# Gate logits of a graph-attention and mixture-of-experts kernel: twelve f16 products on split operands instead of f32 products

### What is the reference?

```python
def _L0_ffn_ref(x, Wg, bg, W1, b1, W2, b2):
    logits = x @ Wg + bg                      # (tokens, 256) @ (256, 8)
    w, idx = jax.lax.top_k(logits, K)         # K = 2
    w = jax.nn.softmax(w, axis=-1)
    h = jax.nn.silu(jnp.einsum('bsh,ehf->ebsf', x, W1) + b1[:, None, None, :])
    y = jnp.einsum('ebsf,efh->ebsh', h, W2) + b2[:, None, None, :]
    comb = jnp.einsum('bske,bsk->ebs', jax.nn.one_hot(idx, E, dtype=x.dtype), w)
    return jnp.einsum('ebsh,ebs->bsh', y, comb)
...
    x = x + _L0_gnn_ref(_layernorm(x, axis=-1), adj, ...)   # attention over each graph's edges
    x = x + _L0_ffn_ref(_layernorm(x, axis=-1), ...)
```

### What was edited?

The transposed norm is kept in SBUF as two f16 halves: ScalarE writes the high half in place of the f32 copy, and VectorE writes the low half, the PSUM value less the high half. VectorE does this in each tick between `mask` and `join`. The gate weights, times 256, are split in the same way once at the start, and `gate_logits` makes three f16 products for each of its four f32 ones. `copy_logits` also scales by 1/256. TensorE's waits on the copy become waits on the low half.

```diff
-        xnT = [arena(KT * N).rearrange("p (k n) -> p k n", k=KT) for _ in range(2)]
+        xnT = [arena(KT * N, F16).rearrange("p (q k n) -> p q k n", q=2, k=KT) for _ in range(2)]
...
-                    nc_act(xnT[g.slot(2)], xnT_ps, ACT.Copy).then_inc(xnT_copied, 1)
+                    nc_act(xnT[g.slot(2)][:, 0, :, :], xnT_ps, ACT.Copy).then_inc(xnT_hi_ready, 1)
...
+                v.tensor_scalar(wg_parts[:, 0, :, :], wg_sb[:, :, :], WSCALE, None, ALU.mult).then_inc(wg_steps, 1)
+                dve.wait_ge(wg_steps, 1)
+                v.scalar_tensor_tensor(out=wg_parts[:, 1, :, :], in0=wg_sb[:, :, :], scalar=WSCALE,
+                                       in1=wg_parts[:, 0, :, :], op0=ALU.mult, op1=ALU.subtract).then_inc(wg_steps, 1)
...
+            def xnT_low(g):
+                if g.within(GRAPHS):
+                    dve.wait_ge(xnT_hi_ready, g.i + 1)
+                    v.tensor_tensor(xnT[g.slot(2)][:, 1, :, :], xnT_ps, xnT[g.slot(2)][:, 0, :, :], ALU.subtract)\
+                        .then_inc(xnT_lo_ready, 1)
...
-                    v.tensor_tensor(lg[:, c:c + RB, :], lg_ps, bg_sb[:, :, :], ALU.add).then_inc(logits_copied, 1)
+                    v.scalar_tensor_tensor(out=lg[:, c:c + RB, :], in0=lg_ps, scalar=1.0 / WSCALE, in1=bg_sb[:, :, :],
+                                           op0=ALU.mult, op1=ALU.add).then_inc(logits_copied, 1)
...
                 mask(k.back(1))
                 go_on(choice)
+                xnT_low(k.back(8))
                 join(k.back(3))
...
-                        pe.wait_ge(xnT_copied, g.i)
+                        pe.wait_ge(xnT_lo_ready, g.i)
...
-                    pe.wait_ge(xnT_copied, g.i + 1)
+                    pe.wait_ge(wg_steps, 2)
+                    pe.wait_ge(xnT_lo_ready, g.i + 1)
...
                     for r in range(RB):
+                        n = 0
                         for k in range(KT):
-                            ins = mm(lg_ps[:, r, :], xnT[g.slot(2)][:, k, r * P:(r + 1) * P], wg_sb[:, k, :],
-                                     start=(k == 0), stop=(k == KT - 1))
+                            for part, other in ((0, 0), (0, 1), (1, 0)):
+                                ins = mm(lg_ps[:, r, :], xnT[g.slot(2)][:, part, k, r * P:(r + 1) * P],
+                                         wg_parts[:, other, k, :], start=(n == 0), stop=(n == 3 * KT - 1))
+                                n += 1
```

More of the change, by code:

```diff
@@ L166, in build_gat_moe @@
         wg_sb = sb("wg_sb", [P, KT, E], F32)
+        wg_parts = sb("wg_parts", [P, 2, KT, E], F16)
         bg_sb = sb("bg_sb", [P, RB, E], F32)
@@ L276, in build_gat_moe @@
         xnT_ready = sem("xnT_ready")
-        xnT_copied = sem("xnT_copied")
+        xnT_hi_ready = sem("xnT_hi_ready")
+        xnT_lo_ready = sem("xnT_lo_ready")
+        wg_steps = sem("wg_steps")
         logits_ready = sem("logits_ready")
```

### What does the profiler show before the change?

The page is one execution under the profiler, slowest core; times in us unless marked ns, Lnnn a source line. Parts: engine busy times, 40 slices in busy tenths (PEclk is TensorE's granted clock), DMA queues, the critical chain, the costliest instruction groups (busy, mean ns, idle before and its releaser), DMA issues.

```text
span 1106.5 us, 31171 instructions
## 1 busy us (share of the span) xinstructions
PE 987.8 (89%) x8241; PEld 855.4 (77%) x8258; DVE 652.6 (59%) x1788; ACT 508.3 (46%) x1123; POOL 466.0 (42%) x496
## 2 busy tenths in 40 slices
PE   4898998896119989999999999999999999999993
PEld 3777776775108878888888888888888888888883
DVE  4798998986707774554554545545455454554551
ACT  2687776775315653343343433434334344343340
POOL 3336777778851333333333333333333333333332
PEclk9899998997559999999999999999999999999997
DMA  5444555534565853433333333333433433333332
GB/s 188 159 128 126 187 161 169 160 122 154 189 203 154 193 121 45 57 53 50 51 53 48 52 53 43 53 52 48 53 54 45 57 53 43 54 44 55 53 37 26
DMA packets 161604, 100.77 MB, mean 91 GB/s; under 512 B 101840, under 2 KB 155280, under 8 KB 161424
## 3 DMA queue, kind: packets, MB, share of 16 engines
q1 hardware_dynamic: 134960, 64.50, 23.6%
q0 software_dynamic: 26592, 35.67, 18.9%
HBM read 34.95 MB, written 46.57 MB: 74 GB/s over the span
## 4 chain that ended last, share of the span: by engine, by line
PE 68%; DVE 10%; issue 9%; POOL 6%; ACT 3%; DMA 2%; ACTq 1%; DVEq 1%; SPq 0%; POOLq 0%; another core or an unknown queue 0%
PE o_ps L1267 32%; PE bank L1247 28%; POOL expert_rows L538 5%; PE o_ps L1138 3%; PE bank L1152 2%; DVE row_region L1074 1%; PE bank L1164 1%; DMA out_dram<-yout,place_tok 1%; DVE row_region L1072 1%; DVE ysum L1084 1%; PE bank L1198 1%; DVE row_region L869 1%; ACT W L661 1%; DVE stat L761 1%; ACT act L693 1%
## 5 line engine op out<-in xcount | busy, mean ns | idle before, releaser
L1247 PE MATMUL bank<-xT,W 128*128 128x256 f16 x3408 | 386.2, 274 | 43.5 <-DMA xT<-expert_rows 40.9
L1247 PEld LDWEIGHTS bank<-xT,W 128*128 x3408 | 333.9, 98 | 84.7 <-issue 44.4
L1267 PE MATMUL o_ps<-W,row_region 128*128 x3408 | 383.8, 273 | 4.4 <-issue 0.9
L566 POOL DMA_INDIRECT out_dram<-yout,place_tok x142 | 239.4, 1686 | 331.1 <-DMA out_dram<-yout,place_tok 246.2
L1267 PEld LDWEIGHTS o_ps<-W,row_region 128*128 128x128 f16 x3408 | 330.5, 98 | 51.8 <-issue 13.8
L693 ACT ACTIVATE act<-bank,b1T 128x256 f32<-128x256 f32 x568 | 232.3, 470 | 89.7 <-DVE row_region L1074 46.2
L705 ACT ACTIVATE yout<-ysum,place_w 128x256 f32<-128x256 f32 x142 | 64.4, 500 | 364.9 <-DVE ysum L1084 299.7
L1072 DVE CAST row_region<-act 128x512 f16<-128x512 f32 x284 | 122.8, 432 | 164.1 <-ACT act L693 163.3
L1074 DVE TENSOR_TENSOR row_region<-act,row_region 128x512 f16<-128x512 f32 x284 | 196.7, 693 | 9.8
L1084 DVE SCALAR_TENSOR_TENSOR ysum<-o_ps,b_sb 128x512 f32<-128x512 f32 x71 | 49.0, 691 | 181.1 <-PE o_ps L1267 179.8
L538 POOL DMA_INDIRECT expert_rows<-row_region,slot x128 | 137.8, 1077 | 41.4 <-issue 37.1
(11 more groups left out here) (131 smaller groups left out, 727.3 us busy)
## 6 DMA issues: line engine op xcount, KB each, us to landing
stage<-in_L_ffn_W_dram SPq DMA_DIRECT2D x16, 1024.0 KB, 5.8
W<-in_x_dram SPq DMA_DIRECT2D x32, 256.0 KB, 3.0
W<-in_adj_dram SPq DMA_DIRECT2D x32, 256.0 KB, 4.2
out_dram<-W SPq DMA_DIRECT2D x16, 256.0 KB, 3.2
out_dram<-x SPq DMA_DIRECT2D x16, 256.0 KB, 3.2
expert_rows<-template SPq DMA_DIRECT2D x9, 260.0 KB, 2.6
out_dram<-yout,place_tok POOLq DMA_INDIRECT x142, 4.1
expert_rows<-row_region,slot POOLq DMA_INDIRECT x128, 3.7
```

The lines of the kernel that those rows point to most:

```text
L566: nc.gpsimd.indirect_dma_start(out, bass.IndirectOffsetOnAxis(ap=place_tok[v.slot(2)][:, s:s + 1], axis=0), yout[v.slot(2)][:, s, :], None ...
L1247: ins = mm(h_ps[j][:, f % 2, :], W[:, bass.ds(e * (4 * HALF) + at, P)], xT[t.slot(2)][:, k, :], start=(n == 0), stop=(n == 5))
L1267: ins = mm(y_ps[t.slot(2)][:, s, :], src[:, f, s * P:(s + 1) * P], W[:, bass.ds(e * (4 * HALF) + at, H)], start=(n == 0), stop=(n == 3 * F ...
```

### How fast was the old version?

| | |
|---|---|
| time, median of 3 runs | 1113.03 us (1110.45 to 1113.86) |
| the profiled execution, its own time | 1108.34 us |
| its span | 1106.5 us |
| busy over the span: PE, DVE, ACT, POOL | 987.8, 652.6, 508.3, 466.0 us |
| busy in 100 to 200 us: PE, DVE, ACT, POOL | 89.91, 88.88, 69.94, 78.59 us |
| busy in 200 to 300 us: PE, DVE, ACT, POOL | 66.05, 80.90, 60.64, 78.07 us |
| granted TensorE clock, 0 to 100, 100 to 200, 200 to 300 us | 0.93, 0.93, 0.80 |

### What did the forecast say?

The prediction took a loop of VectorE and ScalarE, over 8 us a tick, as the bound. About 24 ticks at +1.4 us give 34 us, taken as 31; 1113 + 31 gives 1144 us, range 1127 to 1164.

### What happened to the run time?

The edit cost 5.6% of the run time.

| | before | after |
|---|---|---|
| median, us | 1113.44 (1110.45 to 1114.72, 4 runs) | 1175.55 (1171.94 to 1180.57, 4 runs) |
| ratio to before | | 1.0565, 95% interval 1.052 to 1.061 |
| span of the profiled execution, us | 1106.5 | 1170.1 |
| DVE busy in 100 to 200 us | 88.88 | 73.48 |
| granted clock in 100 to 200 us | 0.93 | 0.79 |

The kernel became slower by 62 us. The second stage starts 63.3 us later and is then 0.7 us longer from its first to its last start, so all of the loss is in the first stage. The logits now start from 55.9 to 345.5 us, 9.3 us a tick, in place of 7.3 us.

What follows compares the result with a forecast made beforehand.

Steps and rivals of the forecast that it cites:

- TensorE gains 0.6 us a graph, worth it only where TensorE sets the tick: Gate logits on TensorE: 1.1 us a graph falls to about 0.5, helping only where TensorE sets the tick.
- The pass costs about 0.6 us a graph: VectorE's added pass over 128x512 in the first stage: 0.68 us, about 0.6 from start to start.
- VectorE can't catch up, since the wait closes a loop: First stage: VectorE and ScalarE form one loop of over 8 us a tick, so join's 1.4 us delay stays.
- VectorE would be idle for 0.8 us a tick: VectorE ahead of join, waiting for ScalarE's copy: 0.8 us idle in the tick shown, join 1.4 us later.
- 24 ticks pay, and the last ones absorb their share: Ticks 8 to 31, about 24, at +1.4 us give 34 us; last ticks, led by GpSimd's scatters, absorb theirs.
- The further 3 us taken off for ticks with slack: First stage: a few ticks were said to have slack already, so 34 us was taken as 31.

### Why was the prediction right in direction and wrong in size?

The kernel went from 1113.4 to 1175.6 us (ratio 1.0565, interval 1.052 to 1.061); 1144 us was predicted, with 1127 to 1164 as the range. The main cause is VectorE's wait for ScalarE's copy of the transposed norm. The change put it into VectorE's order between mask and join, ahead of work that the other engines need. With that wait at its place and the pass behind it, which makes the low half, cut from 512 columns to two, the kernel still took 1158.4 us (+4.2% over before). With the pass at full length there, waiting for nothing, it took 1126.9 us (+1.5%). With neither pass nor wait it took 1114.2 us (+0.2%, interval -0.1 to +0.6%). With the whole change kept and only ScalarE's copy put ahead of its first norm it took 1129.3 us, and VectorE's idle time before the pass fell from 53.9 to 7.8 us.

- **TensorE gains 0.6 us a graph, worth it only where TensorE sets the tick: right.** The twelve f16 products take 0.44 us a graph in place of 1.14. With the products alone changed no gain could be told from the noise; TensorE then waited for ScalarE's second norm, 14.3 us in place of 2.0.
- **The pass costs about 0.6 us a graph: right.** It takes 0.69 us. Alone it cost some 16 us over 32 graphs, 0.5 us each.
- **VectorE can't catch up, since the wait closes a loop: right in kind, but one of its legs was missed.** The prediction closed the loop over VectorE and ScalarE only, from ebias (the bias of the exponentials, which VectorE writes) to exponentials to norm to copy, and held that it is longer than what TensorE needs. The trace after shows ScalarE's first norm waiting for TensorE's attention product for 27.8 us in all, and TensorE's node scores, which stand ahead of that product, waiting for VectorE's logits for 37.5 us. With eight buffers for the first norm, which frees it from that product, the kernel took 1145.3 us (+3.3% over before), and the idle time before the pass was 26.8 us in place of 53.9. So TensorE's leg was worth up to 2.4% of the time, 26 us; "up to", since the norm waited for that product in the kernel before too (11.8 us), and that kernel was not run with eight buffers. Node scores and logits share a PSUM bank, and the program lets TensorE begin the scores only when VectorE has read the logits. The Trainium skill, "PSUM — Partial Sum Buffer", section on PSUM bank collisions, says that two engines may not be in one bank and quadrant at once; no run here did without that wait.
- **VectorE would be idle for 0.8 us a tick: the step that failed.** In the sum this term was 24 times 0.8, or 19 us. The trace after has 53.9 us of it in 27 ticks, 2.0 us each, and the wait with a pass of two columns cost some 46 us of time. The prediction read the figure from one tick, and the kernel before had it for every tick. There, join could be set against the end of ScalarE's copy in each of the 27 ticks that have both. The copy ended later than join started in all 27, by 0.47 to 2.87 us, 39.9 us in sum, 1.48 us on average; the tick that the prediction read, with 0.8, was among the lowest. It was one in which VectorE also picked experts and so reached join late, and in which the attention product ran at the higher clock. One tick later in the same trace of before, join starts at 152.36 and the copy ends at 155.22, 2.9 us later: VectorE had no experts to pick, and the product took 3.58 us in place of 1.98 (granted clock 0.50 there), so that the norm waited 1.44 us for it:

```profile
141.82 1.98 PE L1138 MATMUL o_ps<-W 128*128 128x257 f32 x8
...
149.97 3.58 PE L1138 MATMUL o_ps<-W 128*128 128x257 f32 x8
...
152.36 0.69 DVE L845 TENSOR_TENSOR W<-W 128x512 f32<-128x512 f32 x1
...
153.65 1.09 ACT L604 ACTIVATE W<-W,shift,rstd 128x256 f32<-128x256 f32 x2 [1.44 <-PE o_ps L1138]
154.65 0.57 ACT L646 ACTIVATE W<-bank 128x512 f32<-128x512 f32 x1
```

  The full sum, 39.9 us of waits and 32 passes of 0.6 us, is 59 us, and 62 us were measured. The rows for it were there before the change. That it comes so close is partly luck: by the runs the wait cost some 46 us in place of 39.9, as the idle time itself grew to 53.9, and the pass some 16 in place of 19.
- **24 ticks pay, and the last ones absorb their share: nearly right.** The last ebias comes at 250.8 us before and at 314.9 after, 64.0 us later; the last logits are 61.6 us later. So the loss is made from tick 8 to tick 34, and the ticks behind those add none. 27 ticks paid, not 24. The further 3 us taken off for ticks with slack had no ground: in no tick of the kernel before was the copy done when join started.
- **The clock of TensorE was left out of the sum, and it is what made TensorE's leg long.** The attention product takes 1.98 us at 2.4 GHz and up to 3.77 us at 1.2 GHz. In the trace after the copy ended 3.55 to 3.65 us behind ebias in the 8 ticks with a fast product, as the prediction had it, and 4.06 to 6.22 us behind in the 17 with a slow one; the kernel before had 6 slow ones. Freed from the product by eight buffers, the copy ended 3.55 to 3.65 us behind ebias in all 25 ticks, slow products or not. The lower clock in turn came with the wait. TensorE's idle time ahead of its node scores, put down to VectorE's logits, rose from 11.2 to 37.5 us, and the granted clock from 100 to 200 us fell from 0.93 to 0.79. It was 0.85 with the wait and a pass of two columns, 0.88 to 0.91 in the three kernels that kept a full pass and had little or no wait, and 0.93 with neither. So the wait lowers the clock, and the lower clock lengthens the wait. How much of the 62 us would be left at the full clock throughout was not measured; the 26 us of TensorE's leg bound only what the clock did by way of the first norm.

That one waiting instruction holds up everything behind it on VectorE is in the trace after: VectorE stood idle for 3.03 us ahead of the pass, until 155.66, though the input of join, next in its order, was there at 151.02. It agrees with the Trainium skill, "TensorE: Matmul & The Clock Gate", Part 1, section "Architectural detail", on engine queue depths, by which ScalarE and VectorE are "strict FIFO".

### What carries over to other kernels?

When work is put into an in-order engine's tick, set the end of its producer against the start of the next instruction in every tick of the trace before, not in one: those gaps are a first estimate of the price, and here they summed to 39.9 us where one tick, taken 24 times, had promised 19. Then follow the producer back through all engines. If the chain returns to an instruction that stands behind the new one, expect to pay most of each gap: here 51.8 us of waits, behind a pass cut to two columns, cost some 46 us. Look also at what a lower clock does to the legs on TensorE, in the ticks of the trace before that already have it. The cure here was the place: the same pass about 2 us later in VectorE's order, or its producer one step earlier in ScalarE's, brought the loss from 5.65% to about 1.6%, at no cost in work.

### What did the runs show of the hardware?

- Small f16 matmuls are much cheaper than f32 ones: twelve of 128x8 with their weight loads took 0.44 us of TensorE's time, four f32 ones (eight instructions) 1.14 us. No gain from it could be told from the noise here, as TensorE then waited for ScalarE.
- A VectorE instruction of 0.17 us, once a graph for 32 graphs, cost the kernel some 46 us, since it waited; one of 0.68 us that did not wait cost some 16 us.
- Eight f32 matmuls of 128x257 took 1.98 us at the 2.4 GHz level and up to 3.77 us at 1.2 GHz; small f16 ones of 128x8 stayed at 0.17 us each (166 to 178 ns) at either level. The granted clock fell when TensorE waited for other engines (0.93 to 0.79) and came back with the waits gone.
- Costs in a loop of three engines added up within their intervals: pass 1.5% (1.0 to 2.0), wait 4.2% (3.5 to 4.8), both 5.65% (5.2 to 6.1).
